# Four stacked graph layers on eight cores: shares of three engines redealt, contractions padded to 128 rows, new order and banks

## What was changed

VectorE now subtracts the row maximum of two units (layer 0 graph 1, layer 1 graph 0) in which TensorE did it. The rounding of the late weights and of their sums moves from ScalarE to VectorE, the former in four pieces. The three `keep_warm` calls are gone. Operands that had 33 or 21 partitions have 128, with zeros in the added ones. `w1` has its own transfer straight into the place where a ScalarE copy put it, and the last output tile is issued from ScalarE's queue. The order of the work on all engines and the banks are new; of the order only some lines are shown.

```diff
-SUBTRACT = [["pe", "pe", "pe", "pool"],
-            ["pe", "pool", "pool", "pool"]]
+SUBTRACT = [["pe", "dve", "pe", "pool"],
+            ["dve", "pool", "pool", "pool"]]
+
+
+PIECES = [(0, 4), (4, 7), (7, 10), (10, 13)]
...
-        row_select = sb("row_select", [33, P])
-        ones_rows = sb("ones_rows", [33, P], F32R)
-        brel = sb("brel_parts", [33, NT * P], F32R)
+        row_select = sb("row_select", [P, P])
+        ones_rows = sb("ones_rows", [P, P], F32R)
+        brel = sb("brel_parts", [P, NT * P], F32R)
...
-        factorsT = per_graph("factorsT", [TERMS, 2 * N], F32R)
+        factorsT = per_graph("factorsT", [P, 2 * N], F32R)
...
+        def dve_turn(a, hp, g):
+
+            return PAIR * (turns("dve", a, g) + (a and turns("dve", 0, B - 1))) - 1 + hp
...
-            sp.dma_start(cst[:, EARLY:SPLIT], consts[:, EARLY:SPLIT]).then_inc(sem("consts"), 16)
+            sp.dma_start(w_ext[1][:, 0:P], consts[:, EARLY:EARLY + P]).then_inc(sem("w1_loaded"), 16)
+            sp.dma_start(cst[:, EARLY + P:SPLIT], consts[:, EARLY + P:SPLIT]).then_inc(sem("consts"), 16)
...
-            for t in range(NT):
-                sp.wait_ge(sem("l3_last_out"), t + 1)
-                sp.dma_start(out[B - 1][:, t, :], y_out[B - 1][:, t, :]).then_inc(sem("stored"), 16)
+            sp.wait_ge(sem("l3_last_out"), 1)
+            sp.dma_start(out[B - 1][:, 0, :], y_out[B - 1][:, 0, :]).then_inc(sem("stored"), 16)
...
-            def keep_warm(name, n):
-
-                pe.wait_ge(sem(emptied[name][0]), emptied[name][1])
-                for _ in range(n):
-                    pe.matmul(bank_of[name][:, 0:P], ones[:], ones[:], start=True, stop=True)
...
-                    pe.wait_ge(sem("w_copy"), a + 1)
+                    pe.wait_ge(*((sem("w_copy"), 1) if a == 0 else (sem("w1_loaded"), 16)))
...
+                elif who == "dve":
+                    pe.wait_ge(sem("dve_shift"), dve_turn(a, hp, g))
                 else:
-                    pe.wait_ge(sem(f"l{a}_{who}_shift_p{hp}"), turns(who, a, g))
+                    pe.wait_ge(sem(f"l{a}_pool_shift_p{hp}"), turns(who, a, g))
...
-            spread(1, 1, 0, name="H"); spread(1, 0, 0, name="A"); keep_warm("E", 7); turn_scores(0, 0, 3, name="B")
-            back01(0, 3, name="D"); project(1, 2, name="F"); keep_warm("E", 3); spread(1, 1, 2, name="F")
-            turn_scores(1, 1, 2, name="A"); keep_warm("E", 3); turn_x2(0, name="H"); aggregate(1, 2, name="A")
...
-                act.activation(factorsT[g][:], place["factors", g, None][0:TERMS, :], ACT.Copy).then_inc(sem("l2_factorsT"), 1)
+                act.activation(factorsT[g][0:TERMS, :], place["factors", g, None][0:TERMS, :], ACT.Copy).then_inc(sem("l2_factorsT"), 1)
...
-            def split_weights():
-                act.wait_ge(sem("late_consts"), 16)
-                act.activation(w_hi[:], w_raw[:], ACT.Copy).then_inc(sem("w_hi"), 1)
-
-            def copy_weights(a):
-
-                act.wait_ge(sem(("w0_loaded", "consts")[a]), 16)
-                act.activation(w_ext[a][:, 0:P], c(f"w{a}"), ACT.Copy).then_inc(sem("w_copy"), 1)
-
-            def round_sums():
-
-                act.wait_ge(sem("w_sum"), 1)
-                act.activation(sum_hi[:].rearrange("p (j d) -> p j d", d=P), sums, ACT.Copy).then_inc(sem("sum_hi"), 1)
+            def copy_weights():
+
+                act.wait_ge(sem("w0_loaded"), 16)
+                act.activation(w_ext[0][:, 0:P], c("w0"), ACT.Copy).then_inc(sem("w_copy"), 1)
...
-                               c("brel")[0:33, :].unsqueeze(1).broadcast_to([33, NT, P]), ACT.Copy).then_inc(sem("brel_hi"), 1)
+                               c("brel").unsqueeze(1).broadcast_to([P, NT, P]), ACT.Copy).then_inc(sem("brel_hi"), 1)
...
+            act.wait_ge(sem("l3_last_out"), NT)
+            act.dma_start(out[B - 1][:, 1, :], y_out[B - 1][:, 1, :]).then_inc(sem("stored"), 16)
...
-            def split_weights(k0, k1):
-
-                gp.wait_ge(sem("w_hi"), 1)
+            def split_weights(piece):
+
+                k0, k1 = PIECES[piece]
+                gp.wait_ge(sem("w_hi"), piece + 1)
...
+                link(gp.memset(factorsT[g][:].bitcast(F32), 0.0))
...
+            def round_weights(piece):
+
+                k0, k1 = PIECES[piece]
+                if piece == 0:
+                    dve.wait_ge(sem("late_consts"), 16)
+                dve.tensor_copy(w_hi[:, k0 * 2 * P:k1 * 2 * P], w_raw[:, k0 * 2 * P:k1 * 2 * P]).then_inc(sem("w_hi"), 1)
+
+            def round_sums():
+
+                dve.wait_ge(sem("w_sum"), 1)
+                dve.tensor_copy(sum_hi[:].rearrange("p (j d) -> p j d", d=P), sums).then_inc(sem("sum_hi"), 1)
+
+            def shift(a, hp, g):
+
+                dve.wait_ge(sem(f"l{a}_leaky_p{hp}"), g + 1)
+                dve.wait_ge(sem(f"l{a}_floor"), g + 1)
+                for t in range(NT):
+                    for h in range(PAIR):
+                        at = t * HEADS + PAIR * hp + h
+                        last = dve.tensor_scalar(low[g][:, hp, t, h, :], low[g][:, hp, t, h, :], 1.0,
+                                                 small[a][g][:, 2, at:at + 1], ALU.mult, ALU.add)
+                last.then_inc(sem("dve_shift"), 1)
...
+            pads(0); maxima(0, 0, 0, t=1); maxima(0, 1, 0, t=1); edges0(1); floors(0, 0); maxima(0, 1, 1); pads(1)
+            edges0(2); maxima(0, 0, 1); edges0(3); floors(0, 1); maxima(0, 1, 2); shift(0, 0, 1); extend_bias()
+            maxima(0, 0, 2); pads(2); shift(0, 1, 1); floors(0, 2); maxima(0, 0, 3); round_weights(0); finish0(0)
+            extend1(); maxima(0, 1, 3); norm0(0); round_weights(1); round_weights(2); floors(0, 3); finish0(1)
+            edges1(0); edges1(1); norm0(1); round_weights(3); maxima(1, 0, 0); finish0(2); maxima(1, 1, 0)
```

More of the change, by code:

```diff
@@ L551, in _ @@
             warm(2)
[L552 to L556, removed]
@@ L568, in _ @@
[L568 to L572, removed]
@@ L578, in _ @@
[L578 to L597, removed]
@@ L598, in _ @@
-            convolve3(0); turn_h(2, name="B"); back2(3, t=1, name="C"); convolve3(1); convolve_root(2)
-            relate(2, name="B"); turn_h(3, t=0, name="F"); convolve3(2); relate(3, t=0, name="F")
-            convolve_root(3, t=0); turn_h(3, t=1, name="G"); relate(3, t=1, name="G"); convolve_root(3, t=1)
-            convolve3(3, t=0); convolve3(3, t=1)
+            spread(0, 1, 0, name="D"); spread(0, 0, 0, name="B"); project(0, 0, name="A"); project(0, 1, name="H")
+            spread(0, 1, 1, name="H"); spread(0, 0, 1, name="A"); project(0, 2, name="E"); project(0, 3, name="B")
@@ new lines, in _ @@
+            turn_scores(0, 0, 0, name="G"); turn_scores(0, 1, 0, name="D"); spread(0, 1, 2, name="F")
+            turn_scores(0, 3, 0, name="E"); turn_scores(0, 2, 0, name="B"); spread(0, 0, 2, name="D")
+            spread(0, 0, 3, name="C"); place_bias(name="B"); aggregate(0, 0, name="G"); turn_scores(0, 0, 1, name="E")
+            turn_scores(0, 1, 1, name="D"); spread(0, 1, 3, name="B"); turn_scores(0, 3, 1, name="H")
+            turn_scores(0, 2, 1, name="D"); back01(0, 0, name="A"); turn_scores(0, 2, 2, name="H")
@@ new lines, in _ @@
+            aggregate(0, 1, name="E"); turn_scores(0, 3, 2, name="D"); turn_scores(0, 1, 2, name="G")
+            back01(0, 1, name="C"); turn_x1(0, name="A"); turn_scores(0, 0, 2, name="E"); project(1, 0, name="H")
+            aggregate(0, 2, name="G"); spread(1, 0, 0, name="H"); turn_scores(0, 1, 3, name="F"); turn_x1(1, name="B")
+            back01(0, 2, name="D"); turn_scores(0, 0, 3, name="C"); turn_scores(0, 2, 3, name="G")
+            project(1, 1, name="F"); spread(1, 1, 0, name="G"); spread(1, 0, 1, name="A")
@@ new lines, in _ @@
+            turn_scores(0, 3, 3, name="B"); spread(1, 1, 1, name="G"); aggregate(0, 3, name="H"); turn_x1(2, name="F")
+            project(1, 2, name="E"); back01(0, 3, name="B"); spread(1, 0, 2, name="G"); turn_scores(1, 1, 0, name="F")
+            turn_scores(1, 0, 0, name="C"); turn_scores(1, 2, 0, name="H"); spread(1, 1, 2, name="A")
+            turn_scores(1, 1, 1, name="D"); turn_scores(1, 3, 0, name="F"); turn_scores(1, 0, 1, name="E")
+            turn_scores(1, 2, 1, name="C"); aggregate(1, 0, name="D"); turn_x1(3, name="E")
@@ new lines, in _ @@
+            turn_scores(1, 3, 1, name="H"); back01(1, 0, name="C"); project(1, 3, name="E"); aggregate(1, 1, name="D")
+            spread(1, 1, 3, name="G"); turn_scores(1, 2, 2, name="E"); turn_scores(1, 3, 2, name="H")
+            spread(1, 0, 3, name="F"); turn_scores(1, 0, 2, name="G"); turn_scores(1, 1, 2, name="B")
+            back01(1, 1, name="D"); turn_x2(0, name="C"); aggregate(1, 2, name="H"); turn_scores(1, 3, 3, name="E")
+            turn_scores(1, 2, 3, name="A"); message(0, name="F"); back01(1, 2, name="B")
@@ new lines, in _ @@
+            turn_scores(1, 0, 3, name="G"); turn_scores(1, 1, 3, name="A"); conv1(0, name="F"); state_new(0, name="H")
```

(112 more changed lines are left out.)

24 lines of the change are left out of this document (removed).

## The program it belongs to

```python
x = _layernorm(x + _L0_gnn_ref(x, adj, W, a))       # attention, 4 heads: leaky, masked, softmax over 256 nodes
x = _layernorm(x + _L1_gnn_ref(x, adj, W_proj, a_w, bias))   # attention again, edge weights, bias
x = _layernorm(x + _L2_gnn_ref(x, ...))             # conv1, conv2 with 17 taps, exp(-dist) message passing, GRU gates
x = _layernorm(x + _L3_gnn_ref(x, adj, ...))        # layer norm, adj @ h @ W_rel + b_rel + h @ W_root, relu
# attention of layers 0 and 1, for one head:
e = e_i[:, None] + e_j[None, :]
e = jnp.where(e > 0, e, 0.2 * e)
e = jnp.where(adj > 0, e, NEG_INF)
out = softmax(e, axis=-1) @ h
```

## The kernel as it stood

| what | value |
|---|---|
| time, median of 3 runs | 130.55 us (130.37 to 130.74) |
| span of the profiled execution, slowest of 8 cores | 129.4 us (cores: 127.7 to 129.4) |
| TensorE busy | 118.0 us (91%), 1052 matmul records |
| VectorE busy | 95.9 us (74%) |
| ScalarE busy | 85.0 us (66%) |
| GpSimd busy | 64.8 us (50%) |
| granted TensorE clock, core 0 | 0.994 |

### Its profile

One profiled execution on the slowest core, in us unless ns is written; L12 is line 12 of the kernel. 1 busy time (PEld: TensorE's weight loads), 2 busy tenths in 40 slices (PEclk: granted clock), 3 DMA queues, 4 the chain that ended last, 5 costly groups with the idle time before them and its releaser, 6 DMA issues.

```text
span 129.4 us, 3159 instructions; the slowest of 8 cores (127.7 to 129.4 us)
## 1 busy us (share of the span) xinstructions
PE 118.0 (91%) x1052; PEld 102.8 (79%) x1052; DVE 95.9 (74%) x369; ACT 85.0 (66%) x196; POOL 64.8 (50%) x165
## 2 busy tenths in 40 slices
PE   6979999999899999997999999999999999999810
PEld 6958969967778786775777989999999899998700
DVE  0289999896966888898769997507377887789751
ACT  3029999999899799959997746206263315763730
POOL 4000450299999989996995445103000620047770
PEclk9999999999999999999999999999999999999997
DMA  3899983332000000000000000000000000000031
GB/s 78 180 289 292 315 292 120 81 103 67 3 0 5 0 3 5 0 0 0 5 0 0 0 5 3 0 0 8 0 0 0 0 0 5 0 0 0 0 126 43
DMA packets 3760, 6.56 MB, mean 51 GB/s; under 512 B 416, under 2 KB 2592, under 8 KB 3616
## 3 DMA queue, kind: packets, MB, share of 16 engines
q1 hardware_dynamic: 3456, 6.09, 15.7%
q10 hardware_dynamic: 288, 0.26, 1.1%
HBM read 5.83 MB, written 0.52 MB: 49 GB/s over the span
## 4 chain that ended last, share of the span: by engine, by line
PE 68%; DVE 10%; POOL 8%; DMA 4%; issue 3%; ACT 3%; POOLq 0%; ACTq 0%; DVEq 0%
DMA cst<-in_consts 4%; POOL w_lo L793 4%; PE bank_C L331 3%; PE bank_B L447 3%; PE bank_B L439 2%; PE bank_B L438 2%; DVE stat L955 2%; PE bank_C L313 2%; PE bank_B L313 2%; ACT area L619 2%; PE bank_E L439 2%; PE bank_E L447 2%; PE bank_E L438 2%; DVE area L964 2%; PE bank_A L331 1%
## 5 line engine op out<-in xcount | busy, mean ns | idle before, releaser
L612 ACT ACTIVATE area<-area,he 128x256 f32<-128x256 f32 x64 | 27.1, 507 | 1.7 <-DVE small L1009 1.7
L842 POOL TENSOR_SCALAR area<-area,small 128x256 f32<-128x256 f32 x32 | 15.2, 500 | 1.5 <-DVE small L1026 1.5
L864 POOL TENSOR_TENSOR stat<-stat,mhalf 128x2 f32<-128x2 f32 (+2 forms) x18 | 13.5, 749 | 1.5
L858 POOL TENSOR_SCALAR stat<-stat 128x2 f32<-128x2 f32 (+1 forms) x5 | 1.0, 192 | 22.8 <-DVE stat L958 22.6
L793 POOL TENSOR_TENSOR w_lo<-w_raw,w_hi 128x256 fp32r<-128x256 f32 x13 | 9.7, 780 | 0.0
L863 POOL TENSOR_SCALAR stat<-stat 128x2 f32<-128x2 f32 (+1 forms) x13 | 2.8, 215 | 8.2 <-DVE stat L958 7.4
L827 POOL TENSOR_TENSOR brz<-cst 128x2 f32<-128x2 f32 x1 | 0.2, 194 | 12.1 <-DMA cst<-in_consts 12.1
L313 PE MATMUL bank_B<-cst,area 128*128 128x128 f32 x24 | 5.4, 278 | 0.7 <-POOL area L842 0.4
L547 PE MATMUL bank_H<-ones 128*128 128x128 f32 x20 | 4.4, 412 | 1.0 <-DVE ones L1193 1.0
L1009 DVE CUSTOM_DVE_ANT_0 area<-adj,bank_D 128x256 f32<-128x256 f32 x12 | 4.3, 417 | 1.2 <-PE bank_D L294 1.2
L1009 DVE DVE_READ_ACCUMULATOR2_ANT small<- 128x1 f32 x64 | 5.2, 82 | 0.0
(11 more groups left out here) (503 smaller groups left out, 444.7 us busy)
## 6 DMA issues: line engine op xcount, KB each, us to landing
w_raw<-in_consts SPq DMA_DIRECT2D x1, 1664.0 KB, 12.8
adjT<-in_adjT SPq DMA_DIRECT2D x4, 256.0 KB, 3.6
adj<-in_adj SPq DMA_DIRECT2D x3, 256.0 KB, 6.1
cst<-in_consts SPq DMA_DIRECT2D x1, 697.0 KB, 8.1
x<-in_x SPq DMA_DIRECT2D x4, 128.0 KB, 8.2
xT<-in_xT SPq DMA_DIRECT2D x3, 128.0 KB, 6.1
out<-area SPq DMA_DIRECT2D x3, 128.0 KB, 2.7
adj<-in_adj SPq DMA_DIRECT2D x2, 128.0 KB, 5.3
```

What stands on the lines that cost most here:

```text
L612: last = act.activation(low[g][:, hp, t, h, :], sc[g][:, hp, t, h, :], ACT.Prelu, bias=he[g][:, t, at:at + 1], alpha=SLOPE)
L842: last = gp.tensor_scalar(low[g][:, hp, t, h, :], low[g][:, hp, t, h, :], 1.0, small[a][g][:, 2, at:at + 1], ALU.mult, ALU.add)
L864: last = gp.tensor_tensor(rstd, var, mhalf[:, 0:kinds * n].rearrange("p (k t) -> p k t", k=kinds), ALU.pow)
```

## Expected

Four engines were taken as near their limits together in the attention layers, TensorE alone from 70 to 110 us. About a quarter of TensorE's 6.4 us was counted: 130.55 - 1.6 = 128.9 us, range 126.4 to 131.3 us.

## Measured

The kernel needs nearly the same time, 0.25% less.

The changed kernel takes 130.3 us (median of 14 runs, 130.02 to 130.58) against 130.66 us for the kernel before (median of 14 runs): a ratio of 0.9975, 95% interval 0.9964 to 0.9985. Three runs of the kernel before, at 144.8 us, were slow ones, and the ratio leaves them out. A change of 0.25% is 0.33 us, where 1.6 us were forecast.

A forecast was written before the change was run, and what follows sets the result against it.

The forecast's parts named there:

- TensorE loses 6.4 us of work that lies on the chain of waits, and a quarter of it is gained: Attention layers: 32 matmuls (3.5 us) and the keep_warm calls (2.9 us) go; about a quarter of 6.4 us gained.
- VectorE gets 6.8 us, and a part of it slides behind the attention layers: Attention layers: rounding 2.7, sums 0.8, subtractions 3.3 us; part of layer 2's work slides into 12 us free after 70 us.
- The subtraction leaves TensorE for a gain: Attention layers, two units: TensorE sheds 32 matmuls, 3.5 us; VectorE takes 16 subtractions of 256 columns, 3.3 us.
- The rounding leaves ScalarE, which is nearly full: Attention layers: ScalarE, busy 56.1 us from 10 to 70 us, loses 3.0 + 1.0 us of rounding, falling to about 52.
- Padding adds rows, not columns, and I count nothing for it.: Operands padded to 128 partitions: claimed to add no columns to the matmuls, so counted as no time.
- The forecast's way to the other side: Attention layers: VectorE becomes the limit, half its 6.8 us shown, half TensorE's saving idle: about 132.5 us; slower overall, chance 0.21.

## Review

### Why the gain was a fifth of the forecast

The main cause of the measured outcome: two effects of about two microseconds nearly cancel. The padding of the 21- and 33-row operands to 128 rows saved 2.4 us (without it the changed kernel took 1.0161 of the time before, with it 0.9975). All else together cost 1.6%, about 2.1 us, and of this the new shares of the engines have 0.9 us: with the subtraction back on TensorE and the rounding back on ScalarE, in the new order, the ratio was 0.9906. The profiles show a loss and a gain in different stretches: by the medians of the eight cores the 17-tap convolution begins 1.2 us later than before, and from there to the end 1.7 us less pass.

- **TensorE loses 6.4 us of work that lies on the chain of waits, and a quarter of it is gained. This step failed.** With just that work taken out of the kernel before, and nothing given to VectorE, the ratio was 1.0021 (0.9969 to 1.0072), and the 17-tap convolution began at the same 71.9 us on the slowest core. TensorE was 57.7 of 60 us busy, and the chain of waits named it for 68% of the span. But seven of the thirteen dummy matmuls (whose result nobody reads) stood in a wait for GpSimd, which grew from 0.45 to 1.90 us when they went, and a second path was as long: ScalarE's 3.0 us rounding instruction ended at 25.94 us, the path through TensorE at 26.01, and GpSimd's split of the late weights and its subtraction followed. With TensorE's work gone, ScalarE's share of the chain rose from 3% to 21%. A chain names one path and not the one that ends 0.07 us sooner, and dummy matmuls hide a wait.
- **VectorE gets 6.8 us, and a part of it slides behind the attention layers.** VectorE did become the fullest engine and the pace there (41% of the chain, from 10%), but the size was off. The 16 subtractions were put at 3.3 us and took 5.3: half a 512-column row of 415 ns is 0.21 us, while a 256-column subtraction steps by 0.26 us alone and by 0.48 us beside GpSimd's. The rounding with its sums took 3.7 us where 3.5 were forecast. In all VectorE was busy 8.3 us more, 6.3 of them ahead of the first convolution matmul. With the subtractions left out 2.3 us came off, and with the rounding on ScalarE 1.3 us.
- **The subtraction leaves TensorE for a gain.** In the new order it is worth the same on either engine: back on TensorE the ratio was 0.9965, against 0.9975. It costs nothing only when neither does it (0.9798).
- **The rounding leaves ScalarE, which is nearly full.** ScalarE was busy 56.1 of 60 us, and yet with the rounding back on it, now in pieces, the ratio was 0.9877: three of the pieces went into a stretch in which it had waited 2.6 us. That the pieces and not the place made the difference to the old 3.0 us instruction is an inference; pieces on ScalarE in the old order were not run.
- **"Padding adds rows, not columns, and I count nothing for it." This step failed too,** and by more than the whole measured gain: 2.4 us. It was read off the columns alone. The timeline of the kernel before would have shown it: from the start of the two 21-row distance matmuls to the next instruction pass 0.42 us, where two full 256-column matmuls take 0.24:

```profile
76.84 0.28 PE L439 MATMUL bank_B<-stream_hi,w_hi 128*128 128x256 f32 x1
77.05 0.50 PE L396 MATMUL bank_D<-factorsT 21*128 21x256 f32 x2
77.47 0.70 PE L459 MATMUL bank_H<-area 128*128 128x256 f32 x2
```

The range, 126.4 to 131.3 us, held the 130.3 us, but the reasons for its centre did not hold, and that the time came out on the forecast side is luck: the padding, put at nothing, outweighed a loss. The forecast's way to the other side, VectorE as the limit with half of its work and half of TensorE's saving shown, came nearer to what happened; but its 132.5 us do not follow from its own terms, as 130.55 + 3.4 - 3.2 is 130.8 us.

The new order and banks, the w1 transfer and the last store's queue were never alone; what they cost or bring apart from each other stays open. With the old shares the ratio was 0.9906, and the padding's 0.0186 is in it; if the padding is worth as much there, all of these together come to 1.009, a small loss. That sum carries the uncertainties of three comparisons. Part of this loss is a cost of the few-row matmuls themselves: the new order sets the four bias matmuls apart, so without padding each pays the price that in the kernel before the four paid once. Padding in the old order was not run; at 0.38 us for each of the four pairs and for the one row of four it would save an estimated 1.9 us at most, 1.5 of them behind the start of the convolution, where 1.7 us less pass in the changed kernel.

### What to carry to other kernels

Before counting an engine's saved work as time, take it out alone and look whether the next stage starts earlier. Look also at when the other input of each wait on the chain was ready: a path that ends 0.07 us sooner can become the limit at once. Where filler work stands, its removal shows the real wait. Compare the start-to-start step of every odd-shaped matmul with its neighbours', in the stretch that TensorE fills: matmuls with few contraction rows between full ones can cost more than their own columns. Before a long copy moves to another engine, try it in pieces where it is: here the rounding in pieces was 1.3 us cheaper on ScalarE than on VectorE. A cost scaled from a longer instruction leaves out what does not shrink with the columns, and what the engine loses beside a neighbour.

### What the runs showed of the hardware

**A change in the number of contraction rows costs TensorE time at both ends.** In the changed kernel without the padding the two distance matmuls start 0.20 us after their predecessor instead of 0.12, hold TensorE for 0.44 instead of 0.23 us, and the first full matmul behind them steps by 0.22 instead of 0.13 us. A single 33-row matmul of 256 columns between full ones costs 0.39 us more than with 128 rows. Several such matmuls in a row pay the price once: the four 33-row bias matmuls of the kernel before go on at 0.12 us from the second on:

```profile
113.06 0.38 PE L522 MATMUL bank_F<-brel_parts,ones_rows 33*128 33x256 f32 x1
113.28 0.28 PE L522 MATMUL bank_G<-brel_parts,ones_rows 33*128 33x256 f32 x1
113.40 0.28 PE L522 MATMUL bank_H<-brel_parts,ones_rows 33*128 33x256 f32 x1
113.52 0.28 PE L522 MATMUL bank_D<-brel_parts,ones_rows 33*128 33x256 f32 x1
```

The Trainium skill, "TensorEngine Tiling (Array Packing)", section Key Properties, says that changing the tiling mode drains TensorE. If a matmul of 21 or 33 rows runs in another mode than one of 128, it would pay on the way in and on the way out, and the traces fit that, with 0.38 us for a pair of 21-row matmuls. That the mode does change here is an inference; the kernel asks for no tiling, and no run shows the mode.

**VectorE and GpSimd slow each other.** An 8-column VectorE instruction takes 0.62 and 0.65 us while GpSimd subtracts w_hi from w_raw, and 0.15 and 0.17 us as that ends, at 44.60 us. VectorE, then GpSimd, in the changed kernel:

```profile
43.32 0.62 DVE L1045 SCALAR_TENSOR_TENSOR small<-small,he 128x8 f32<-128x8 f32 x1
43.98 0.65 DVE L1046 SCALAR_TENSOR_TENSOR small<-small 128x8 f32<-128x8 f32 x1
44.55 0.15 DVE L1045 SCALAR_TENSOR_TENSOR small<-small,he 128x8 f32<-128x8 f32 x1
44.73 0.17 DVE L1046 SCALAR_TENSOR_TENSOR small<-small 128x8 f32<-128x8 f32 x1
```

```profile
42.51 2.09 POOL L788 TENSOR_TENSOR w_lo<-w_raw,w_hi 128x256 fp32r<-128x256 f32 x3
```

The new subtractions feel it too. Four of them run while GpSimd is idle, eight beside GpSimd's own subtractions, which begin at 45.40 us:

```profile
20.37 1.13 DVE L957 TENSOR_SCALAR area<-area,small 128x256 f32<-128x256 f32 x4
44.82 3.00 DVE L957 TENSOR_SCALAR area<-area,small 128x256 f32<-128x256 f32 x8
```

Alone one takes 0.35 us and they start every 0.26 us ((1.13 - 0.35) / 3). Of the eight the last three start at 46.29, 46.78 and 47.26 us, every 0.48 us, and take 0.56 us each. GpSimd is held up as well. Four of its subtractions pass in 1.86 us, 0.47 us each, where VectorE runs other work; here the first takes 0.83 us, and later ones start at 46.20, 46.69 and 47.17 us:

```profile
30.53 1.86 POOL L838 TENSOR_SCALAR area<-area,small 128x256 f32<-128x256 f32 x4 [0.41 <-DVE small L1046]
45.40 0.83 POOL L838 TENSOR_SCALAR area<-area,small 128x256 f32<-128x256 f32 x1 [0.80 <-DVE small L1046]
```

So the two engines take turns, and part of VectorE's extra load came with the neighbour. The Trainium skill, "SBUF — State Buffer", section "SBUF: two separate sides", describes the port pair that VectorE and GpSimd share as an exclusive lock held for a whole instruction. The turns and the waits of the short VectorE instructions agree with a lock. The time of a turn does not agree with one held for the whole of both instructions: that would be 0.26 + 0.47 = 0.73 us for the two, and they pass every 0.48 us.
